# First cross attention: row maxima turned by VectorE and moved by DMA, mask added on two row tiles

### What does this kernel compute?

```python
def _L0_xattn_ref(query, key, value, mask, Wq, bq, Wk, bk, Wv, bv, Wo, bo):
    ...                                   # q, k, v projected, 16 heads of 16
    scores = jnp.einsum('bhqd,bhkd->bhqk', q, k) / jnp.sqrt(jnp.float32(D_K))
    scores = jnp.where(m == 0, jnp.float32(NEG_INF), scores)
    p_attn = jax.nn.softmax(scores, axis=-1)
    x = jnp.einsum('bhqk,bhkd->bhqd', p_attn, v)
    ...
x = x + _L0_xattn_ref(_layernorm(x, axis=-1), ctx_1024, ctx_1024, mask_BxSxS2_ik1, ...)
```

### Which lines change?

The turning product, its identity and the two copies by ScalarE go. VectorE transposes the two columns of the split maxima in blocks of 32, and the SyncE queue brings them to the two pairs of query rows in eight small transfers per head. The turned mask is laid out so that the mask of a bank lies on half the partitions, twice; it is added by four products on row tiles of 64, with the identity or the identity with its halves exchanged. The maxima products stand one step earlier, so that the head after next has three of them done in place of two. A slice of the matrix powers is divided between two maxima; the tile statistics are 2 per head and a rest behind the last head.

```diff
-MAX_AT = {1: 2, 3: 3, 5: 4, 7: 5, 9: 6, 11: 7}
-NEXT_FIRST_MAX_AT = 13
-TURN_MAXIMA_AT = 13
+FIRST_MAX_PLACES = {1: (2,), 3: (3,), 5: (4,), 7: (5,), 9: (6,), 11: (7,), 13: (8,), 15: (9, 10)}
+MAX_PLACES = {1: (3,), 3: (4,), 5: (5,), 7: (6,), 9: (7,), 11: (8,), 13: (9,), 15: (10,)}
+SPLITS, ROWS_IN = 4, 8 * 16
...
+            def maxima_rows(h):                                   # SyncE
+                sp.wait_ge(a_split, SPLITS * (h + 1))
+                for x in range(2):
+                    r = TILE_ROWS * x + 32
+                    for b_ in range(4):
+                        sp.dma_start(qryS[r:r + 2, h % KEY_SLOTS, :].rearrange("p (t b q) -> p t b q", t=QT, b=4)[:, :, b_, :],
+                                     turned_blocks[32 * b_:32 * b_ + 2, :, :]).then_inc(a_rows, 16)
...
-                def maxima_rows(h, u):                            # ScalarE
-                    act.wait_ge(a_turned, b * H + h + 1 + ONE)
-                    for x in range(2):
-                        r = TILE_ROWS * x + 32
-                        act.activation(qryS[r:r + 2, u, :], TURNED[r:r + 2, 0:S], ACT.Copy).then_inc(a_rows, 1)
...
-                    if i == 1 and h:                              # TensorE, maximum_scores
-                        pe.wait_ge(a_rows, 2 * h)
...
-                def turn_maxima(h):
-                    pe.wait_ge(a_split, (h + 1) * 3)
-                    for t in range(QT):
-                        for r in (32, 96):
-                            mm = pe.matmul(TURNED[r:r + 32, t * P:(t + 1) * P], msplit[:, t, :], identh, start=True, stop=True,
-                                           skip_group_check=True)
-                    mm.then_inc(a_turned, 1)
...
-                        pe.matmul(exp_bank(h, m), identb, maskT[:, 2 * m:2 * m + 2, :].rearrange("p k q -> p (k q)"),
-                                  start=True, stop=False, skip_group_check=True)
+                    for y in range(2):                            # exponents
+                        for x in range(2):
+                            rows_ = slice(TILE_ROWS * x, TILE_ROWS * x + TILE_ROWS)
+                            pe.matmul(exp_bank(h, n + x), (identb if x == y else ident_swapped)[rows_, :],
+                                      maskT[rows_, 2 * (n + y):2 * (n + y) + 2, :].rearrange("p k q -> p (k q)"),
+                                      start=(y == 0), stop=False, skip_group_check=True)
                     if n == 0:
-                        pe.wait_ge(a_rows, 2 * (h + 1))
+                        pe.wait_ge(a_rows, ROWS_IN * (h + 1))
...
-                        if not last and n in MAX_AT:
-                            maximum_scores(h + 1, (u + 1) % KEY_SLOTS, MAX_AT[n])
-                        if not last and not last_but_one and n == NEXT_FIRST_MAX_AT:
-                            maximum_scores(h + 2, (u + 2) % KEY_SLOTS, 0)
+                        for i in () if last else (FIRST_MAX_PLACES if first else MAX_PLACES)[n]:
+                            if i < MAX_STEPS:
+                                maximum_scores(h + 1, (u + 1) % KEY_SLOTS, i)
+                            elif not last_but_one:
+                                maximum_scores(h + 2, (u + 2) % KEY_SLOTS, i - MAX_STEPS)
...
-                        if n == TURN_MAXIMA_AT and not last:
-                            turn_maxima(h + 1)
-                        if not last and not last_but_one and n == EXP_STEPS - 1:
-                            maximum_scores(h + 2, (u + 2) % KEY_SLOTS, 1)
...
+                        if 1 <= h <= HEAD_SLICES and i == SLICE_AT:          # VectorE
+                            power_terms_of(13 + h)
+                        if 1 <= h <= HEAD_SLICES and i == SLICE_SUM_AT:
+                            power_summed(13 + h)
...
+                    dve.wait_ge(a_split, g * SPLITS + 3)
+                    if h:
+                        dve.wait_ge(a_rows, ROWS_IN * h)
+                    dve.transpose(turned, msplit.rearrange("p t c -> p (t c)")).then_inc(a_split, 1)
```

More of the change, by code:

```diff
@@ L78 @@
 ROWS_LIMIT = 60000.0
-STAT_FROM = 2
-TILE_LOADS = (8, 10, 12, 14)
+STAT_FROM, HEAD_STATS = 2, 2
+TILE_LOADS = (6, 8, 10, 12)
 NKC = (S2 + S) // P
@@ L144 @@
 HEAD_SLICES = 14
-SLICE_AT = 3
+SLICE_AT, SLICE_SUM_AT = 3, 5
 LAST_SLICES = SLICES - HEAD_SLICES - 14
@@ L213, in program @@
         identb = QR[:, 0:64].bitcast(BF16)
-        identh = RS[:, 16064:16128].bitcast(F16)
+        turned = RS[:, 16064:16096].bitcast(F16)
+        turned_blocks = turned.rearrange("p (t q) -> p t q", t=QT)
+        ident_swapped = RS[:, 16192:16256].bitcast(BF16)
         msplit = QR[:, 64:96].bitcast(F16).rearrange("p (t c) -> p t c", t=QT)
@@ L239, in program @@
         RB = [TP[0], TP[1], PJ[0], PJ[1]]
-        OT, TURNED = PJ[0], S2_
+        OT = PJ[0]
         MT = [S0, S1, S2_, OP]
@@ L328, in program @@
         a_max_mm, a_max_taken, a_split = sem("a_max_mm"), sem("a_max_taken"), sem("a_split")
-        a_turned, a_rows = sem("a_maxima_turned"), sem("a_maxima_in_queries")
+        a_rows = sem("a_maxima_in_queries")
         mt_mm, mt_out = sem("mask_turned"), sem("mask_turned_out")
@@ L728, in _ @@
             sp.wait_ge(kp_d[1], KEYS_STORED)
+            def maxima_rows(h):
[5 more added lines that the diff above has]
+                                     turned_blocks[32 * b_:32 * b_ + 2, :, :]).then_inc(a_rows, 16)
+            maxima_rows(0)
             sp.wait_ge(pja_out, RING + NPJ)
@@ L731, in _ @@
                 tile_load(u, u, stat_in)
-            for h in range(KEY_SLOTS, H):
+            for h in range(1, H):
+                maxima_rows(h)
+                if h + KEY_SLOTS > H:
+                    continue
+                h += KEY_SLOTS - 1
                 sp.wait_ge(a_scored, (h - KEY_SLOTS + 1) * EXP_STEPS)
@@ L889, in _ @@
                 pool.wait_ge(mask_ready, 4)
-                pool.tensor_copy(identh, ident[:, :]).then_inc(consts, 1)
+                pool.tensor_copy(ident_swapped[:, 0:64], ident[:, 64:128]).then_inc(consts, 1)
+                pool.tensor_copy(ident_swapped[:, 64:128], ident[:, 0:64]).then_inc(consts, 1)
                 pool.memset(VH[:, :, :, 17:32], 0.0).then_inc(vh_zero, 1)
@@ L935, in late_terms @@
                             .then_inc(taps, 1)
-            pool.wait_ge(a_split, 3 * H)
+            pool.wait_ge(a_split, SPLITS * H)
             pool.wait_ge(taps, TAP_END + ONE)
@@ L1078, in exps @@
                             out_taken(h - 1)
-                        if n == TURN_MAXIMA_AT and not last:
-                            maxima_rows(h + 1, (u + 1) % KEY_SLOTS)
                         if n == POST_TAKEN_AT and last:
@@ L1085, in _ @@
                     act.wait_ge(kp_d[m], KEYS_STORED)
-                maxima_rows(0, 0)
                 for h in range(KEY_SLOTS):
@@ L1383, in _ @@
             pe.sem_inc(a_weighed, 4)
-            pe.sem_inc(a_turned, ONE)
             pe.sem_inc(tile_turn, 4)
@@ L1418, in mask_turned @@
                     for kk in range(2):
-                        c = 2 * j + kk
-                        pos = c // 8 * 1024 + c // 2 % 2 * 512 + c // 4 % 2 * 256 + c % 2 * P
+                        i, y = divmod(j, 2)
+                        pos = i // 2 * 1024 + i % 2 * 256 + kk * P + y * TILE_ROWS
                         for t in range(QT):
-                            mm = pe.matmul(MT[j % 4][:, (2 * kk + t) * P:(2 * kk + t + 1) * P], maskb[:, t, pos:pos + P], identb,
-                                           start=True, stop=True)
+                            for x in range(2):
+                                mm = pe.matmul(MT[j % 4][TILE_ROWS * x:TILE_ROWS * x + TILE_ROWS, (2 * kk + t) * P:(2 * kk + t + 1) * P],
+                                               maskb[:, t, pos + 512 * x:pos + 512 * x + TILE_ROWS], identb,
+                                               start=True, stop=True, skip_group_check=True)
                     mm.then_inc(mt_mm, 1)
@@ L1460, in maximum_scores @@
                     mm.then_inc(a_max_mm, 1)
-                def turn_maxima(h):
-                    pe.wait_ge(a_split, (h + 1) * 3)
-                    for t in range(QT):
-                        for r in (32, 96):
-                            mm = pe.matmul(TURNED[r:r + 32, t * P:(t + 1) * P], msplit[:, t, :], identh, start=True, stop=True,
-                                           skip_group_check=True)
-                    mm.then_inc(a_turned, 1)
                 def exponents(h, u, n):
                     if h == H - 1 and n == 0:
-                        pe.wait_ge(a_rows, 2 * (h + 1))
+                        pe.wait_ge(a_max_taken, H * MAX_STEPS + 2)
                     for m in (n, n + 1):
@@ L1482, in exponents @@
                             pe.wait_ge(a_exp, g - EXP_RING + 1)
-                        pe.matmul(exp_bank(h, m), identb, maskT[:, 2 * m:2 * m + 2, :].rearrange("p k q -> p (k q)"),
```

(36 more changed lines are left out.)

### Where does the old version spend its time?

One profiled execution on the slowest core, in us unless ns is written; L12 is line 12 of the kernel. 1 busy time (PEld: TensorE's weight loads), 2 busy tenths in 40 slices (PEclk: granted clock), 3 DMA queues, 4 the chain that ended last, 5 costly groups with the idle time before them and its releaser, 6 DMA issues.

```text
span 836.8 us, 20305 instructions; the slowest of 8 cores (831.6 to 836.8 us)
## 1 busy us (share of the span) xinstructions
PE 783.4 (94%) x8492; PEld 499.8 (60%) x8492; DVE 616.8 (74%) x982; ACT 527.5 (63%) x886; POOL 493.5 (59%) x404
## 2 busy tenths in 40 slices
PE   5997999999999989999889999999999999989988
PEld 3485232222222238854749696878778786958666
DVE  5679899999999878866376777787776777666342
ACT  3662777676767778773468686868676766753232
POOL 3899486767677836850028584857668594942000
PEclk9999999999999999989999999999999999999999
DMA  8952311121210403377000000000000000420000
GB/s 266 333 163 83 99 31 41 52 66 30 69 51 21 128 13 117 101 255 220 2 20 3 20 2 20 3 21 2 21 2 22 1 3 2 174 104 2 2 1 9
DMA packets 31410, 53.83 MB, mean 64 GB/s; under 512 B 3613, under 2 KB 24271, under 8 KB 30288
## 3 DMA queue, kind: packets, MB, share of 16 engines
q1 hardware_dynamic: 31318, 52.53, 20.1%
HBM read 43.44 MB, written 9.08 MB: 63 GB/s over the span
## 4 chain that ended last, share of the span: by engine, by line
PE 70%; DVE 17%; DMA 6%; issue 3%; ACT 2%; SPq 1%; POOL 1%; DVEq 0%; ACTq 0%
PE score_bank L1714 8%; PE proj_bank L1507 7%; PE turn_bank L1777 7%; PE score_bank L1719 6%; DVE WA L2370 6%; PE proj_bank L1719 4%; PE turn_bank L1483 4%; PE score_bank L1765 3%; PE score_bank L1457 3%; PE turn_bank L1490 3%; DVE RK L2141 2%; PE proj_bank L1714 2%; PE proj_bank L1483 2%; DMA context_normed<-RS 2%; DVE RS L2067 2%
## 5 line engine op out<-in xcount | busy, mean ns | idle before, releaser
L985 POOL TENSOR_TENSOR RV<-RV,RS 128x960 f32<-128x960 f32 x72 | 154.7, 2148 | 8.9 <-POOL RV L985 0.4
L976 POOL TENSOR_TENSOR RS<-RS 128x960 f32<-128x960 f32 (+1 forms) x31 | 57.8, 1876 | 128.8 <-ACT RS L1224 128.8
L859 POOL TENSOR_TENSOR RK<-RK 128x256 f32<-128x256 f32 (+1 forms) x141 | 95.7, 679 | 11.1
L1232 ACT ACTIVATE RS<-RS 128x960 f32<-128x960 f32 x96 | 90.3, 958 | 9.8 <-DVE RS L2346 8.1
L2141 DVE CUSTOM_DVE_ANT_0 RK<-score_bank,RS 128x1024 bf16<-128x1024 f32 x64 | 78.2, 1222 | 14.7 <-PE score_bank L1457 14.4
L1276 ACT ACTIVATE RS<-score_bank 128x960 f32<-128x960 f32 x64 | 62.1, 971 | 40.7 <-DVE WA L2370 23.9
L2141 DVE CUSTOM_DVE_ANT_0 OA<-score_bank,RS 128x1024 bf16<-128x1024 f32 x64 | 77.8, 1216 | 3.0 <-PE score_bank L1457 3.0
L2346 DVE TENSOR_TENSOR RS<-RS,turn_bank 128x960 f32<-128x960 f32 x65 | 73.2, 1145 | 4.5 <-ACT RS L1224 4.5
L1714 PE MATMUL score_bank<-RX,RS 128*128 128x512 f16 x288 | 67.7, 386 | 7.8 <-ACT RS L1276 6.3
L1076 ACT ACTIVATE RK<-turn_bank 128x512 f32<-128x512 f32 x104 | 59.6, 594 | 14.6 <-PE proj_bank L1490 7.1
L2370 DVE TENSOR_TENSOR WA<-score_bank,WA 128x960 f32<-128x960 f32 x48 | 55.5, 1156 | 9.3 <-PE score_bank L1765 6.0
(11 more groups left out here) (411 smaller groups left out, 1781.2 us busy)
## 6 DMA issues: line engine op xcount, KB each, us to landing
RX<-ctx_dram SPq DMA_DIRECT2D x16, 512.0 KB, 5.8
RX<-ctxT_dram SPq DMA_DIRECT2D x4, 1024.0 KB, 12.5
RS<-key_parts SPq DMA_DIRECT2D x32, 128.0 KB
RX<-context_normed SPq DMA_DIRECT2D x8, 512.0 KB, 7.3
RS<-mask_dram SPq DMA_DIRECT2D x3, 1024.0 KB, 19.6
RK<-pairW_dram SPq DMA_DIRECT2D x7, 384.0 KB, 3.2
RS<-key_parts SPq DMA_DIRECT2D x32, 64.0 KB
RV<-ew_dram SPq DMA_DIRECT2D x1, 2048.0 KB
```

What stands on the lines that cost most here:

```text
L859: tap(lambda: pool.tensor_tensor(dst, lo, hi, ALU.add))
L985: pool.tensor_tensor(run, step(0) if s_ == 1 else run, step(s_), ALU.add).then_inc(c_acc, 1)
L1232: act.activation(step(s_), step(s_), ACT.Exp, scale=SCL).then_inc(c_exp, 1)
```

### How long did it take before?

| | before |
|---|---|
| runs | 837.9, 840.93, 905.47 us; median 840.93 us |
| profiled execution, its time and its span | 838.61 us, 836.8 us (slowest core; the others 831.6 to 835.1 us) |
| busy over the span | PE 94%, DVE 74%, ACT 63%, POOL 59% |
| granted TensorE clock, mean of each core | 0.983 to 0.992 |
| first mask product of head 0's exponents | starts at 85.20 us |
| VectorE's split of the last head's maxima | starts at 287.40 us |

### What did the forecast say?

TensorE, busy 98%, was taken to bound the loop over heads, VectorE close behind. About 0.9 us saved per 13.7 us head (6.5%) was cut to 5% of 205 us, 10 us, giving 831 us, range 823 to 840.

### What happened to the run time?

The kernel now needs 9.4% more time.

The changed kernel takes 916.44 us (median of 9 runs, 915.59 to 918.21) against 838.86 us before: ratio 1.0938, 95% interval [1.0918, 1.0957]. It is 78 us slower, where 10 us faster had been forecast. In some executions of these kernels one die ran at a lower granted clock and the time was longer: the ratios and intervals of this document leave those out, the medians beside them do not always, so a ratio need not be the quotient of two medians.

The account below looks back on a forecast made before the run.

Parts of the forecast that it names:

- eight small transfers, issued quickly: Between split and first score of each head: eight quick issues and 1.5 us to land fit within about 3.8 us.
- Mask products on row tiles save TensorE about 0.08 us a pair: Mask products before the score products: no going from whole-array products to row tiles, 0.64 us for a head's eight pairs.
- The whole relief of TensorE: Loop over heads: 0.64 us from the mask plus the turning product's time and waiting, together about 0.9 us, 6.5% a head.
- VectorE then sets the end, and gives up enough of its idle time for 5%: Loop over heads: VectorE gives up its 7 to 8% idle time only in part; gain 5% of 205 us, 10 us.
- The transpose, put at 0.2 us without a row: VectorE's added work per head in the loop: one transpose, estimated at 0.2 us.
- About 3.8 us may pass between split and first score: In each head, about 3.8 us allowed there before the head gets longer, with the maxima finished a step earlier.
- If each issue takes 0.5 us, the time ends near 854 us: Transfers per head: rows after 5.5 us, 1.7 us more stall against 0.8 us gained; slower by over 2% given 0.08.
- The first head loses about 1 us: Ahead of the first head, eight transfers replace a product and two copies, costing about 1 us.

### Why was the prediction wrong?

The forecast was 831 us, 10 us less than before; measured were 916.44 us, 78 us more. The main cause is one step: that eight small transfers, issued quickly, would bring a head's maxima into the query rows before TensorE's first score product needs them. Each issue takes the SyncE queue 0.67 us, though it moves only 0.2 KB; eight in a row take 5.3 us, and the last lands 1.6 us after its start. From the end of VectorE's split (its last operation is the transpose) to the first score product 6.4 us pass, and TensorE stands still for 3.8 us of them on the mean of the 16 heads. Runs with fewer transfers show it. With the standstill filled by repeated products, so that the clock stayed up, and all eight transfers, the loop over heads took 264.2 us; with four transfers it took 225.2 us, with two 213.0 us, against 216.3 us before. From eight to four that is 39 us in 16 heads, 2.4 us a head for four issues.

Of the 72 us by which the loop grew, 24 us are clock: in the changed kernel the products after a standstill run at 1.2 GHz for about 3 us, and when the standstill was filled with repeated mask products the loop fell from 288.3 to 264.2 us. Another 51 us went with six of the eight issues (264.2 to 213.0 us). The changed kernel with two transfers is then 3 us shorter in the loop than the kernel before (213.0 against 216.3 us).

- "Mask products on row tiles save TensorE about 0.08 us a pair" (of exponent steps, eight pairs to a head): nearly right. A pair took 1.59 us in place of 1.65 us, 0.06 us. The Trainium skill, "TensorEngine Tiling (Array Packing)", Key Properties, says that changing the tiling mode drains the engine; the trace fits that, as with one change of mode fewer a pair is these 0.06 us shorter. The whole relief of TensorE, put at 0.9 us of a head's 13.7 us, came out about so: with two transfers and GpSimd's product for the matrix powers made shorter TensorE alone set the head, and it took 12.67 us.
- "VectorE then sets the end, and gives up enough of its idle time for 5%": half right. With two transfers VectorE did set the head, without waiting, but at 13.31 us, 0.4 us below the 13.7 us of before and not 0.7 us. The missing term is GpSimd: VectorE's operations on two SBUF inputs are held while a GpSimd operation runs beside them. The first small operation of the split, 128x2, which takes 0.17 us by itself, took 1.20 to 1.27 us so in 14 of the 16 heads. With two transfers and GpSimd's product made shorter the loop fell to 205.9 us, 10.4 us under before. That is the size of the gain that had been forecast, but in part by luck: TensorE set those heads and not VectorE, and that kernel leaves out transfers and part of a product. In the changed kernel the same operation takes 1.01 us on the mean, 0.30 us before, so about 0.7 us of each of its heads is this hold as well, as its chain of waits reads; no run took it away there. The row-tile mask alone, without the transfers, made the loop 6.8 us longer; by its trace because VectorE's 128x512 product moved onto GpSimd's (2.00 us on the mean in place of 1.25). The Trainium skill, "SBUF — State Buffer", section "SBUF: two separate sides", calls the port pair of the two engines an exclusive lock held for the whole instruction; the trace agrees, the small operation ending 0.03 us after GpSimd's. The transpose, put at 0.2 us without a row, took 0.25 us.
- "About 3.8 us may pass between split and first score": close, and of no help once the transfers took 6.4 us. From the first score of a head to the end of its next split the traces have 10.2 us (13.86 us a head with 3.7 us of transfer, 16.55 us with 6.4 us), so 3.5 us would have kept the 13.7 us of before. This is a closed ring of waits (split, transfer, scores, maxima, split): every us of transfer beyond that lengthens every head by one.
- "If each issue takes 0.5 us, the time ends near 854 us", the case against: the right mechanism, given a chance of 8%, and too small. Four issues in 2.02 us had been read in the trace before; the issues here took 0.67 us, the sum left out the clock, and the 0.8 us a head that it set against the stall did not come, since the ring set the head and not TensorE. The forecast itself had no row for its "quick" issues.
- "The first head loses about 1 us", which the sum of 831 us (841 less 10) then left out: the loop starts 4.7 us later, at 90.9 us, when its transfers have landed, in place of 86.2 us. The first head lost more behind that: from its split to the next passed 21.3 us, where it was 14.7 us before.

The Trainium skill, "DMA: Bandwidth & Descriptors", section "Issuing engines are not separate DMA queues", says that the time to initiate a DMA is usually small beside the DMA itself. Here it was not: 0.67 us to issue and 1.6 us to land, and eight issues came to three times the landing.

What stays open: whether a form with all the data in fewer transfers, or in two queues, would keep the 3 us was not tried; the kernels with two and four transfers left blocks of the rows out.

### What carries over to other kernels?

A small transfer costs its queue as much as a large one (0.62 us for 0.2 KB, 0.42 us for 512 KB here), so the delay of a hand-over by DMA is about the number of issues times the time of one issue, plus a landing. Take that time from the trace before anything else, and set it against the ring of waits that the hand-over closes. When an engine stands still for some us, look at the clock behind it: here it was a third of the loss. And when an engine's relief is counted, look at what the next engine's operations meet on GpSimd: a new order alone moved an operation of 0.17 us to 1.27 us.

### What did the hardware show unexpectedly?

- Issue time on the SyncE queue does not grow with size: 0.62 us for 0.2 KB between SBUF tiles, 0.55 us for 32 KB and 0.42 us for 512 KB from memory, each with 0.04 us between.
- After 3.7 us without products TensorE ran at 1.2 GHz for some 3 us; with the same wait filled by products it stayed at 2.4 GHz, and so it did with waits of 0.98 us (four transfers).
- VectorE's operations with two SBUF inputs and GpSimd's hold each other up: a 128x2 operation of 0.17 us took 1.27 us and ended 0.03 us after GpSimd's product; a 128x512 product of 1.0 us, started with a GpSimd product of 1.27 us, took 2.15 us. In the kernel before, GpSimd's product of 1.27 us took 2.12 us where VectorE's had started 0.04 us ahead of it (171.12 and 171.16 us).
